# One-hot blocks for a table lookup: one two-input VectorE instruction for each part in place of two one-input ones

**Profiler page.** How to read it: one execution, slowest core, us unless ns; L and a number is a source line. 1 busy time by engine, 2 the same in 40 slices (tenths; PEclk the granted TensorE clock), 3 DMA queues, 4 the chain that set the end, 5 groups by cost and what they waited for, 6 DMA issues and landing times.

```text
span 448.2 us, 8178 instructions
## 1 busy us (share of the span) xinstructions
PE 375.8 (84%) x2881; PEld 362.9 (81%) x2881; DVE 221.3 (49%) x717; ACT 172.9 (39%) x337; POOL 322.0 (72%) x314
## 2 busy tenths in 40 slices
PE   2396989598997989797998969898898969989776
PEld 2395979498996979796997969897897959988766
DVE  4558278424493256734395254834286253933031
ACT  2346443316332443435233532526234532434222
POOL 5777788777787778777787778777787777877110
PEclk9679699789896989999799979999699988999689
DMA  8997212242133222241123221231122311311010
GB/s 219 200 243 264 54 47 54 64 135 52 52 76 100 85 53 60 68 134 52 50 75 99 89 52 49 74 135 53 52 69 58 130 53 47 76 52 51 15 35 2
DMA packets 19162, 37.30 MB, mean 83 GB/s; under 512 B 6311, under 2 KB 12107, under 8 KB 19020
## 3 DMA queue, kind: packets, MB, share of 16 engines
q0 software_dynamic: 9824, 20.03, 17.5%
q1 hardware_dynamic: 9324, 17.09, 13.6%
HBM read 33.95 MB, written 0.01 MB: 76 GB/s over the span
## 4 chain that ended last, share of the span: by engine, by line
POOL 63%; issue 20%; DMA 7%; PE 6%; SPq 2%; DVE 1%; ACT 0%; POOLq 0%; ACTq 0%
POOL rows L323 63%; DMA gram<-in_W_top 3%; DMA early<-in_r_dense_features 3%; PE ps_g L407 2%; PE ps_g L426 1%; SPq L268 1%; PE ps_g L343 1%; DMA z_lo<-gram 1%; PE ps_h L441 1%; SPq L259 1%; PE ps_h L451 1%; DMA rows<-in_tbl,ids_cur 1%; PE ps_t L364 0%; DVE gram L501 0%; DVE vec_t L529 0%
## 5 line engine op out<-in xcount | busy, mean ns | idle before, releaser
L323 POOL DMA_INDIRECT rows<-in_tbl,ids_cur x304 | 319.5, 1051 | 95.2 <-issue 92.0
L407 PE MATMUL ps_g<-vec_t 128*122 128x104 f32 x1024 | 131.0, 294 | 3.4 <-ACT vec_t L529 3.2
L407 PEld LDWEIGHTS ps_g<-vec_t 128*122 128x122 f32 x1024 | 128.2, 210 | 5.2 <-issue 2.6
L529 ACT COPY vec_t<-ps_t 128x512 f32<-128x512 f32 (+2 forms) x94 | 73.0, 849 | 122.7 <-PE ps_t L384 66.7
L384 PE MATMUL ps_t<-onehot,tab_hi 125*128 125x256 f32 x424 | 108.1, 293 | 14.3 <-DVE onehot L673 13.8
L501 DVE COPY gram<-ps_g 26x208 f32<-26x208 f32 x128 | 47.1, 368 | 126.1 <-PE ps_g L407 124.8
L384 PE MATMUL ps_t<-onehot,tab_lo 125*128 125x256 f32 x424 | 106.0, 289 | 0.0
L673 DVE TENSOR_SCALAR onehot<-ids_row 125x256 fp32r<-125x256 f32 x448 | 101.0, 295 | 3.7 <-ACT ids_row L568 3.1
L384 PEld LDWEIGHTS ps_t<-onehot,tab_hi 125*128 125x128 f32 x424 | 84.1, 198 | 16.3 <-issue 14.3
L384 PEld LDWEIGHTS ps_t<-onehot,tab_lo 125*128 125x128 f32 x424 | 84.0, 198 | 0.0
L364 PE MATMUL ps_t<-ident,rows 128*128 128x128 f32 x304 | 45.7, 292 | 44.1 <-DMA rows<-in_tbl,ids_cur 36.3
(11 more groups left out here) (50 smaller groups left out, 229.1 us busy)
## 6 DMA issues: line engine op xcount, KB each, us to landing
ids_row<-in_ids_steps SPq DMA_DIRECT2D x7, 896.0 KB
rows<-in_tbl,ids_cur POOLq DMA_INDIRECT x304, 2.5
gram<-in_tbl SPq DMA_DIRECT2D x7, 448.0 KB
z_lo<-gram SPq DMA_DIRECT2D x16, 72.0 KB
early<-in_r_dense_features SPq DMA_DIRECT2D x4, 256.0 KB, 12.3
early<-in_W_top SPq DMA_DIRECT2D x1, 1024.0 KB, 11.5
ids_row<-in_ids_steps SPq DMA_DIRECT2D x1, 768.0 KB
gram<-in_W_top SPq DMA_DIRECT2D x1, 512.0 KB, 16.5
```

The source lines that it names most:

```text
L323: pool.indirect_dma_start(out=rows[:, t, SLOT[f], :], out_offset=None, in_=tables[f], in_offset=bass.IndirectOffsetOnAxis(ap=ids_cur[:, t, ...
L407: last = nc.tensor.matmul(ps_g[g % 2][0:GM, n // GB, (n % GB) * Q * GC:(n % GB + 1) * Q * GC], vec_t[:, t, jj].rearrange("p q v -> p (q v) ...
L529: last = copy(*views)
```

**Old kernel.**

| | before |
|---|---|
| time, median of 3 (us) | 451.02 (450.32 to 452.45) |
| the profiled execution's own time (us) | 450.6 |
| its span (us) | 448.2 |
| TensorE matmul busy | 375.8 us, 84% |
| VectorE busy | 221.3 us, 49%, 717 instructions |
| ScalarE busy | 172.9 us, 39%, 337 instructions |
| GpSimd busy | 322.0 us, 72%, 314 instructions |
| one-hot comparisons on VectorE | 101.0 us, 448 instructions, mean 295 ns |
| chain that ended last | GpSimd 63%, issue 20%, DMA 7%, TensorE 6% |

**Task.**

```python
e = jnp.stack([tbl_0[ids[:, 0]], ..., tbl_25[ids[:, 25]]], axis=1)    # 2048 x 26 x 128
sd = jnp.einsum('bfd,bd->bf', e, dense)
ss = jnp.einsum('bfd,bgd->bfg', e, e)
iu, ju = jnp.triu_indices(26, k=1)
z = jnp.concatenate([dense, sd, ss[:, iu, ju]], axis=1)
h = jnp.concatenate([z, dense], axis=1)                               # 2048 x 607
h = jnp.maximum(h @ W_top1 + b_top1, 0.0)
h = jnp.maximum(h @ W_top2 + b_top2, 0.0)
y = h @ W_top3
```

**Change tried.** ScalarE no longer rewrites the ids in place as block numbers. GpSimd writes the numbers 0 to 7 into a small tile once, ScalarE converts it to float, and VectorE makes each one-hot part, two blocks of 256 samples, with one instruction: it adds the partition's offset to the ids (read twice by a broadcast) and compares the sum with the tile of block numbers (each read 256 times by a broadcast). VectorE waits for the ids' transfer itself.

```diff
-        block_no = ids_row[:].bitcast(fp32)
+        blocks_i = sb("blocks_i", [P, NK], int32)
+        blocks = sb("blocks", [P, NK])
...
+            nc.gpsimd.iota(blocks_i[:], pattern=[[1, NK]], base=0, channel_multiplier=0).then_inc(s_blocks, 1)
...
+            act.wait_ge(s_blocks, 1)
+            nc.scalar.copy(blocks[:], blocks_i[:]).then_inc(s_blocks, 1)
...
-            split_high(0)
-            number_first(0, 1)
-            split_high(1)
-            number_first(1, NX)
-            for x in range(2, NX):
+            for x in range(NX):
                 split_high(x)
...
-            def number_blocks(i):
-
-                act.wait_ge(s_idrow, i * 16 + 16)
-                nc.scalar.activation(block_no[0:PK], ids_row[0:PK], ACT.Identity,
-                                     bias=minus_rowf[0:PK, 0:1]).then_inc(s_block, 1)
...
                     if first and h == 0:
-                        dve.wait_ge(s_blockfirst, 1)
+                        dve.wait_ge(s_rowno, 2)
+                        dve.wait_ge(s_blocks, 2)
+                        dve.wait_ge(s_idfirst, 16)
                     elif h == (NO if first else 0):
-                        dve.wait_ge(s_block, i + 1)
+                        dve.wait_ge(s_idrow, i * 16 + 16)
                     if h >= NO or not first:
                         dve.wait_ge(s_ohused, i * HS + h - NO + 1)
-                    for k in range(HK):
-                        last = nc.vector.tensor_scalar(onehot[0:PK, h % NO, k, :], block_no[0:PK, h // NO, :],
-                                                       float((h % NO) * HK + k), None, ALU.is_equal)
-                    last.then_inc(s_oh, 1)
+                    at = h % NO * HK
+                    nc.vector.scalar_tensor_tensor(
+                        out=onehot[0:PK, h % NO], in0=ids_row[0:PK, h // NO:h // NO + 1, :].broadcast_to((PK, HK, SB)),
+                        scalar=minus_rowf[0:PK, 0:1],
+                        in1=blocks[0:PK, at:at + HK].rearrange("p (k o) -> p k o", o=1).broadcast_to((PK, HK, SB)),
+                        op0=ALU.add, op1=ALU.is_equal).then_inc(s_oh, 1)
```

More of the change, by code:

```diff
@@ L193, in build @@
         s_idrow = sem("s_idrow")
-        s_blockfirst = sem("s_blockfirst")
-        s_block = sem("s_block")
+        s_blocks = sem("s_blocks")
         s_oh = sem("s_oh")
@@ L535, in _ @@
             nc.scalar.copy(minus_rowf[:], minus_row[:]).then_inc(s_rowno, 1)
-            act.wait_ge(s_rowno, 2)
+            act.wait_ge(s_blocks, 1)
+            nc.scalar.copy(blocks[:], blocks_i[:]).then_inc(s_blocks, 1)
             def split_high(x):
@@ L563, in _, with copy_chunks @@
                            staged[:, NX % NSTAGE, :]).then_inc(s_hi, 1)
-            def number_blocks(i):
-                act.wait_ge(s_idrow, i * 16 + 16)
-                nc.scalar.activation(block_no[0:PK], ids_row[0:PK], ACT.Identity,
-                                     bias=minus_rowf[0:PK, 0:1]).then_inc(s_block, 1)
-            def copy_chunks(i, t, between=None):
+            def copy_chunks(i, t):
                 for c in range(0, NC, 2):
@@ L575, in copy_chunks @@
                     copy_gram(nc.scalar.copy, t, c, s_gact)
-                    if c == 0 and between is not None:
-                        number_blocks(between)
             def relu_one(i):
@@ L627, in step @@
                 relu_two(i - 1)
-                copy_chunks(i, 0, between=None if last else i + 1)
+                copy_chunks(i, 0)
                 row_copies(i, 1)
@@ L635, in _ @@
             lookup_copies(0, range(NX - 1, NX), ps_h4)
-            number_blocks(1)
             copy_chunks(0, 0)
```

**After the run.** The edit cost 18.4% of the run time.

The changed kernel takes 531.37 us (median of 10 runs, 530.36 to 532.32) against 449.27 us before (10 runs, 445.13 to 452.45): ratio 1.184, 95% interval 1.180 to 1.188, 18% slower. The profiled execution took 529.5 us, with a span of 526.9 us.

A forecast was written before the change was run, and what follows sets the result against it. The prediction took GpSimd's gathers to bound the kernel: new delays of 26 us, or 41 if in step, against 21 us of old stalls lose 5 to 20 us, giving 456 us, range 441 to 468.

The forecast's parts named there:

- GpSimd bounds the kernel: Whole kernel: GpSimd sets the end, with 319.5 us in 304 gathers and 92.0 us between them; TensorE is behind it.
- The old stalls of about 3 us go: Runs of 40 one-input comparisons: each makes a gather 3.0 us late, about 21 us over seven steps; the change removes them.
- Half a microsecond and more for a part: VectorE's one-hot parts: one two-input instruction of 512 elements should take about 0.6 us, against 0.45 for the pair it replaces.
- each gather there waits for half of an instruction: Gathers beside the 224 two-input instructions (134 us): one passes every 1.55 us, 87 gathers lose 0.3 us each, 26 us.
- gathers may slip between them: Strongest way to the other side: gathers pass between two comparisons (1.2 against 1.25 us), about 441 us; faster had chance 0.33.
- TensorE swallows VectorE's slower pace: Long run: the slower pace costs TensorE 3 us a step, which its 4.5 us a step wait for rows should swallow.

**Why the prediction was wrong.**

The prediction said 456 us (441 to 468), slower; the kernel takes 531.37 us. The direction was right, the size was not.

**What cost the time.** In each step from the second on, one GpSimd gather is caught by the run of 20 two-input comparisons (12 in the first of these steps) and kept waiting until that run and the subtractions behind it are over: 9.9 us in the first, 14.5 to 15.7 us in the six others, where an undisturbed gather takes 0.95 us. GpSimd's gathers set the end, so this goes into the time in full: the gathers grew by 78.6 us and the span by 78.7 us, and 71.7 us of it are the caught gathers of the seven steps. With one wait ahead of each such run, the same instructions at the same pace (13.34 us for 20, against 13.31) and both inputs left in SBUF, the long gathers were gone and the kernel took 448.8 us, 82.6 us less than the changed kernel. With the block numbers of these runs read from PSUM (13.26 us for 20) they were gone too, no gather beside the runs took over 0.95 us, and it took 439.5 us.

**GpSimd bounds the kernel: right.** Its part of the chain rose from 63% to 74%, and the gaps between gathers stayed at 92 us.

**The old stalls of about 3 us go: right, and worth what was said.** They had cost 20.5 us over seven steps (21 forecast). With two one-input instructions that add and compare, and everything else of the change kept, neither the old nor the new stalls appear: all gathers together took only 6.5 us more than 304 undisturbed ones (293.8 us against 304 times 0.945), and the kernel took 424.25 and 424.95 us in the two fastest of its four runs.

**Half a microsecond and more for a part: nearly right.** Forecast 0.6 us, measured 0.66 (13.31 over 20).

**The step that failed: "each gather there waits for half of an instruction".** That gave 0.3 us a gather, 26 us in all; measured, one gather in each of seven steps lost 9 to 15 us, 92.2 us together. The step was drawn from one place in the prologue, where a gather that started within a subtraction got through as soon as that ended, although comparisons followed at once. That subtraction had itself begun after a wait of 6.54 us. It showed one of two behaviours. The other was in the same trace: a gather held for 3.0 us through more than ten comparisons, 0.20 us apart, that had begun before the copies ahead of them were complete. The prediction took that for peculiar to those one-input instructions; the dense runs of two-input instructions here do the same. For these runs the start made the difference. Where VectorE's copies of the pair products stood right ahead of the long run, the gather stayed out to its end. With VectorE made to wait until these copies were complete, the same 20 instructions in 13.34 us let a gather through at every second change, at 1.02 us each, 0.08 us late. With one wait in the middle of the run the first gather was held 6.5 to 7.6 us, the gathers behind it passed until the run ended, and the kernel took 488.8 us. With a wait ahead of every part, no gather in the run waited over 0.5 us, and it took 457.2 us.

The Trainium skill, "SBUF — State Buffer", section "Who interferes with whom", says that a VectorE instruction with two SBUF inputs contends with a GpSimd instruction that reads SBUF, because its second input comes through the shared read interface. The trace agrees as to these instructions: with one input in PSUM, gathers took 0.94 or 0.95 us throughout the run. The same page of the Trainium skill, section "SBUF: two separate sides", has the lock held for the whole instruction; here it held over 20 instructions and four more, in a gather of 14.89 us, and the measurement decides. Two SBUF inputs are not the only way to hold a gather up: beside the one-input comparisons of the kernel before, one took 3.91 us.

**The other side, "gathers may slip between them": in the long runs it was seen only after a wait.** The gathers at 1.02 us behind the wait ahead of the run are what that sentence described. The kernel then took 448.8 us, not the 441 named for it, since the prologue and the subtractions still held gathers up: all gathers together took 318.6 us, against 319.5 in the kernel before.

**TensorE swallows VectorE's slower pace: right for a GpSimd-bound kernel.** With the block numbers in PSUM the pace was the same, and the kernel took 0.979 of the time of the kernel before (interval 0.971 to 0.986).

**What stays open.** That the run starts with instructions already queued behind the copies is a reading that fits the two tests with a single wait; the profile does not show VectorE's queue, so the mechanism inside is not shown. Nor does the reading cover everything. In the changed kernel a run of four began 0.07 us before the small copy of ids ahead of it was complete, and a gather beside it still passed in 1.12 us. With the wait ahead of the long run, the gather that met the subtractions behind it was held to their end (2.37 us at most), although that run had begun empty. Why a run that starts empty does not lock the gathers out later on, though it is as dense, is not shown either, and nor is what ended the holds of about 3 us in the kernel before while the comparisons went on. With the block numbers in PSUM the run also began 0.03 us after the copies ended and not before; that its gathers took 0.94 us against 1.02 with both inputs in SBUF shows that the input matters, but not which of the two ended the long holds. A one-column write between the parts changed nothing (531.2 us), but it ran beside them and opened no gap, so it does not tell whether an instruction that really stands between would do.

**What to carry to other kernels.**

Where GpSimd issues indirect gathers and they set the end, count a VectorE instruction with two SBUF inputs as a claim on the gathers' access, and a dense run of them as one claim as long as the run: 20 of 0.66 us kept one gather out for 14 us. Before merging two one-input instructions into one of two inputs, look at what the run stands behind and at the longest single gather in the timeline, not at the mean; here one wait ahead of the run took the stall away, and it was gone too where one input came from PSUM. And a stall that is already in the trace (here 3 us through a dozen instructions) is to be explained before a rule from another place is applied to its successor.

**What the runs showed of the hardware that was not expected.**

- A run of two-input VectorE instructions held one gather from 137.08 to 151.97 us, through some two dozen instructions; with one semaphore wait ahead of the run, the same run (13.34 against 13.31 us) let gathers pass at 1.02 us each.
- In runs of 40, a one-input comparison of 256 elements took 0.225 us from start to start on float ids (kernel before; 0.20 while a gather was held), and 0.31 us with an added offset on integer ids. Beside the faster form one gather a step lost about 3 us. Beside the slower one gathers took 0.94 or 0.95 us and the delay lay with VectorE: 103 of 448 comparisons took 0.46 to 0.55 us in place of 0.33, each ending some 0.11 us after a gather. The kernel with the slower form had the lowest time of all, 424.25 us.
- A gather that was kept out ended about 0.82 us after the VectorE instruction that kept it out: 151.97 against 151.15 us in the changed kernel, 131.41 against 130.59 with the wait ahead of the run.
- A write of one column issued between two comparisons is recorded 0.01 us after the start of one of them and for 0.06 us, beside it and not behind it.
